# Loads of projections, context keys and position keys issued one Block earlier, semaphores cleared after the expert weights

## The edit

SyncE gets a part in `l0_ffn_weights`: it issues the four projection matrices (64 KB each), the context keys (256 KB) and the position keys (128 KB) there, in that order. In `l0_ffn_up` those six issues are gone, and the clearing of the semaphores comes after the issues of the biases and of the experts' weights, ahead of the wait for `zeroed`.

```diff
@@ -748,6 +748,13 @@
     top_row, pair_spread = m.ps[4][0:1, 0:P], m.ps[5][:, 0:2]
     with nc.Block() as block:
 
+        @block.sync
+        def _(sp):
+            for k, w in enumerate((m.Wq, m.Wk, m.Wv, m.Wo)):
+                sp.dma_start(m.proj_raw[:, k, :], w).then_inc(m.proj_loaded, 16)
+            sp.dma_start(m.CT[:, :], m.ctx_t[:, 0:OWN * P]).then_inc(m.ctx_loaded, 16)
+            sp.dma_start(m.pos_k_raw[:, :, :], m.pos_k.rearrange("t s d -> s t d")).then_inc(m.pos_k_loaded, 16)
+
         @block.vector
         def _(dve):
             dve.tensor_scalar(m.dn_diag[:, :], m.ident[:, :], m.dn_scale[:, 0:1], None, ALU.mult).then_inc(sm.quantized, 1)
@@ -865,12 +872,6 @@
 
         @block.sync
         def _(sp):
-            for sem in m.fresh:
-                sp.sem_clear(sem)
-            sp.dma_start(m.pos_k_raw[:, :, :], m.pos_k.rearrange("t s d -> s t d")).then_inc(m.pos_k_loaded, 16)
-            sp.dma_start(m.CT[:, :], m.ctx_t[:, 0:OWN * P]).then_inc(m.ctx_loaded, 16)
-            for k, w in enumerate((m.Wq, m.Wk, m.Wv, m.Wo)):
-                sp.dma_start(m.proj_raw[:, k, :], w).then_inc(m.proj_loaded, 16)
             sp.dma_start(m.proj_bias[:, 0:1], m.bq.unsqueeze(1)).then_inc(m.proj_bias_loaded, 16)
             sp.dma_start(m.proj_bias[:, 1:2], m.bk.unsqueeze(1)).then_inc(m.proj_bias_loaded, 16)
             sp.dma_start(m.bv_rows[:, :], m.bv.partition_broadcast(P)).then_inc(m.proj_bias_loaded, 16)
@@ -878,6 +879,8 @@
             sp.dma_start(m.W1_sb, m.W1.rearrange("e d h -> d e h")).then_inc(m.moe_loaded, 16)
             for e in (0, 4):
                 sp.dma_start(m.W2_sb[:, e:e + 4], m.W2[e:e + 4].rearrange("e (c p) d -> p e c d", p=P)).then_inc(m.moe_loaded, 16)
+            for sem in m.fresh:
+                sp.sem_clear(sem)
             sp.wait_ge(m.fw.zeroed, 1)
             for p in range(2):
                 sp.dma_start(m.pos_v[p * S:(p + 1) * S, :, p * DH1:(p + 1) * DH1], m.pos_v_in.rearrange("t s d -> s t d")).then_inc(m.pos_loaded, 16)
```

## What the kernel has to compute

```python
def _L0_ffn_ref(x, clip_x, clip_down, w_gate, w_up, w_down):
    xq = _act_fake_quant(x, clip_x[0])
    gate = jnp.einsum('bsh,ih->bsi', xq, _weight_fake_quant(w_gate))
    up = jnp.einsum('bsh,ih->bsi', xq, _weight_fake_quant(w_up))
    h = _act_fake_quant(jax.nn.silu(gate) * up, clip_down[0])
    return jnp.einsum('bsi,hi->bsh', h, _weight_fake_quant(w_down))

def _L1_xattn_ref(query, key, value, pos_k, pos_v, mask, Wq, bq, Wk, bk, Wv, bv, Wo, bo):
    q, k, v = proj(query, Wq, bq), proj(key, Wk, bk), proj(value, Wv, bv)
    A = jnp.einsum('bhtd,bhsd->bhts', q, k)
    Brel = jnp.einsum('bhtd,tsd->bhts', q, pos_k)
    scores = (A + Brel) / math.sqrt(DK)
    ...
    x = jnp.einsum('bhts,bhsd->bhtd', attn, v)
    x = x + jnp.einsum('bhts,tsd->bhtd', attn, pos_v)
    return x.transpose(0, 2, 1, 3).reshape(b, -1, F) @ Wo.T + bo

x = x + jnp.tanh(g_xattn[0]) * _L0_xattn_ref(_layernorm(x), ctx_1024, ctx_1024, ...)
x = x + jnp.tanh(g_ffn[0]) * _L0_ffn_ref(_layernorm(x), ...)
x = x + jnp.tanh(g_xattn[1]) * _L1_xattn_ref(_layernorm(x), ctx_1024, ctx_1024, ...)
x = x + jnp.tanh(g_ffn[1]) * _L1_ffn_ref(_layernorm(x), ...)
```

## Baseline

| | before |
|---|---|
| time, median of 3 runs | 351.29 us (351.08 to 356.2) |
| the profiled execution's own time | 350.94 us |
| span of the slowest core in it (core 5) | 349.2 us |
| spans of cores 0 to 7 | 344.4, 345.9, 337.5, 341.0, 340.0, 349.2, 342.8, 339.5 us |
| busy share of the span | PE 72%, DVE 68%, ACT 51%, POOL 32% |
| 161.0 to 163.6 us | PE busy 0.69 us, DMA share 0.00 |
| 173.2 to 176.4 us | PE busy 0.00, DVE 3.17, ACT 1.09, POOL 1.28 us, DMA share 0.54 |
| 176.4 to 201.0 us | PE busy 14.56, DVE 20.87, ACT 14.15, POOL 7.57 us, DMA share 0.77 |

### One profiled run, no edit

The page is one execution under the profiler, slowest core; times in us unless marked ns, Lnnn a source line. Parts: engine busy times, 40 slices in busy tenths (PEclk is TensorE's granted clock), DMA queues, the critical chain, the costliest instruction groups (busy, mean ns, idle before and its releaser), DMA issues. The chain is left out here.

```text
span 349.2 us, 4754 instructions; the slowest of 8 cores (337.5 to 349.2 us)
## 1 busy us (share of the span) xinstructions
PE 252.4 (72%) x1522; PEld 192.7 (55%) x1522; DVE 235.8 (68%) x550; ACT 178.2 (51%) x393; POOL 113.3 (32%) x153
## 2 busy tenths in 40 slices
PE   0689956699797985015567275797889369999976
PEld 0689853588686874013132042552479337888854
DVE  4799779877888786973969978721920253876750
ACT  1159850377579778425957381450531116757520
POOL 8781041204355525516634100875000000012130
PEclk9999999999999899556986558558955565999995
DMA  3989732100000000000558742198203200600000
GB/s 101 305 185 144 196 108 65 30 2 0 2 0 3 0 1 0 0 3 1 65 169 282 94 82 41 42 202 184 56 2 39 23 1 2 245 0 0 2 0 30
DMA packets 53892, 23.61 MB, mean 68 GB/s; under 512 B 41284, under 2 KB 49324, under 8 KB 53564
## 3 DMA queue, kind: packets, MB, share of 16 engines
q1 hardware_dynamic: 53580, 23.32, 30.1%
q10 hardware_dynamic: 288, 0.00, 0.0%
HBM read 20.09 MB, written 3.23 MB: 67 GB/s over the span
## 5 line engine op out<-in xcount | busy, mean ns | idle before, releaser
L607 PEld LDWEIGHTS banks<-values,c_t 128*128 128x128 f32 x256 | 34.3, 197 | 12.3 <-DVE c_t L417 8.2
L1550 POOL TENSOR_TENSOR KT<-KT,stage_xt 128x512 f32<-128x512 f32 x7 | 9.0, 1290 | 90.2 <-DVE stage_xt L1582 90.2
L607 PE MATMUL banks<-values,c_t 128*128 128x68 f32 x256 | 33.8, 275 | 5.6 <-DVE c_t L417 5.4
L591 PE MATMUL banks<-q_masked,k_pad 128*128 128x256 f32 x128 | 37.5, 421 | 0.0
L417 DVE TENSOR_TENSOR c_t<-banks,decay 128x512 f32<-128x512 f32 x32 | 21.9, 690 | 10.9 <-PE banks L607 6.5
L1634 ACT ACTIVATE W_raw<-banks,b_cols 128x512 f32<-128x512 f32 x32 | 21.1, 685 | 11.1 <-PE banks L1656 9.5
L591 PEld LDWEIGHTS banks<-q_masked,k_pad 128*128 128x128 f32 x128 | 24.1, 208 | 2.7 <-issue 0.3
L684 ACT ACTIVATE decay<-banks 128x512 f32<-128x512 f32 x32 | 19.0, 597 | 12.2 <-PE banks L598 11.9
L252 POOL TENSOR_TENSOR values<-C,value_mean 64x1024 f32<-64x1024 f32 x8 | 15.5, 1936 | 28.5 <-DVE value_mean L322 27.9
L694 ACT ACTIVATE hsq<-banks 64x128 f32<-64x128 f32 x64 | 17.4, 271 | 11.4 <-PE banks L607 10.8
L562 PE MATMUL banks<-gate_w,C 128*128 128x16 f32 x64 | 14.3, 372 | 11.6 <-DMA C<-in_ctx_t_dram 11.6
(11 more groups left out here) (334 smaller groups left out, 674.9 us busy)
## 6 DMA issues: line engine op xcount, KB each, us to landing
X<-in_x_dram SPq DMA_DIRECT2D x4, 512.0 KB, 9.3
C<-in_ctx_t_dram SPq DMA_DIRECT2D x4, 512.0 KB, 10.0
k_pad<-in_ctx_t_dram SPq DMA_DIRECT2D x4, 512.0 KB, 10.5
C<-in_ctx_v_dram SPq DMA_DIRECT2D x4, 512.0 KB, 8.4
W_raw<-in_W_dram SPq DMA_DIRECT2D x1, 2048.0 KB, 14.0
rel_dram<-C SPq DMA_DIRECT2D x8, 256.0 KB, 3.6
W_raw<-rel_dram SPq DMA_DIRECT2D x8, 256.0 KB, 6.3
C<-weight_dram SPq DMA_DIRECT2D x2, 1024.0 KB, 5.9
```

What stands on the lines that cost most here:

```text
L591: ins = pe.matmul(banks[n % SCORE_BANKS].rearrange("p (k c s) -> p k c s", k=MASKS, c=2)[:, :, c, :], m.k_pad[:, 2 * n + c].rearrange("p r ...
L607: ins = pe.matmul(banks[6 + n % 2][:, 4 * W * k:4 * W * (k + 1)], m.c_t[n % 2][:, P * k:P * (k + 1)], tile[:, k], start=True, stop=True)
```

## On the chip

The edit saved 1.1% of the run time.

| | before | after |
|---|---|---|
| median time | 351.59 us (349.19 to 357.59, 14 runs) | 347.38 us (343.85 to 350.51, 14 runs) |
| ratio after to before | | 0.9886, 95% interval 0.9846 to 0.9927 |
| the profiled execution's own time | 350.94 us | 348.98 us |
| span of its slowest core | 349.2 us (core 5) | 347.3 us (core 3) |

A forecast was written before the change was run, and what follows sets the result against it. The prediction took the round of TensorE, ScalarE and VectorE through the feed-forward's eight groups, with one 3.33 us hole, as the bound. 351.3 - 3.1 = 348.2, rounded to 348.4 us; range 346.6 to 351.0.

The forecast's parts named there:

- The bound: Feed-forward's eight groups: the round of TensorE, ScalarE and VectorE bounds, with one hole, TensorE's 3.33 us wait for the projections.
- That the new issues fit the weights' Block: SyncE's six issues take about 3 us from about 155.4, done near 158.5; the Block's last work is at 160.36.
- The strongest way to a slower kernel: Weights' Block: position keys' issue held twice 3.95 us, every engine waits 5.7 us, about 353.9 us; slower by over 2%: 0.02.
- The size: Feed-forward on core 5: closing the hole removes VectorE's 3.13 us idle, so the path sheds about 3.1 us.
- the other cores lose less than core 5: Across cores: the others lose less than core 5's 3.1 us, so 348.2 was rounded to 348.4 us.
- A step left out of the sum: Feed-forward's end: SyncE's last issue, ended at 200.13, comes forward by at least the hole and holds no barrier.

## Review

### Why the prediction was right, and where its sum fell short

The main cause of the gain is that TensorE no longer stops for the four projection matrices. Before, it stood 0.8 to 4.1 us, by core, in front of their transposes, and the groups of the feed-forward behind them stood with it; after, it stands on no core, and the Block's mean fell from 39.16 to 36.51 us. The forecast was 348.4 us, within 346.6 to 351.0, and 347.38 was measured. The kernel with the projections alone made late again gave the wait back (4.2 to 7.5 us), the Block rose to a mean of 42.56 us, on each core by that wait and 0.3 to 0.6 us more, and the time to 353.99 us, against 347.38 for the change and 351.59 for the kernel before.

- **The bound: right.** The forecast took the round of TensorE, ScalarE and VectorE with one hole in it for the bound. With the hole closed by three different programs of SyncE (the change, only the clears late, only the loads early) the Block takes 36.36 to 36.59 us on all 24 cores measured. Before, it took 37.66 to 41.15 us.
- **That the new issues fit the weights' Block: right.** They were forecast at about 3 us of a Block of about 5. On core 5 they took 3.4 us, since one projection's issue took 0.91 us and not 0.43, and the Block stayed at 5.28 us. Over the eight cores they took 2.9 to 4.5 us, so the margin was thinner than forecast: on core 3 SyncE was done only 0.5 us ahead of VectorE. The strongest way to a slower kernel, a SyncE held in that Block for 5.7 us, is a real mechanism, but it needs another order and cost less: with the position keys issued first, the Block grew from 5.28 to between 5.87 and 7.76 us. In the order of the change the held issue is the first bias, which nobody waits for.
- **The size: the right sign, the term a little small.** The forecast took 3.1 us off the path, from VectorE's idle on core 5; that core's Block fell by 40.21 - 36.51 = 3.70 us. A second piece, which the sum did not have, accounts for the rest. VectorE's scaling of `bo_rows` took 0.90 us before, in company of a GpSimd multiplication, and 0.27 after, with GpSimd idle. The timeline of core 5 before:

```profile
182.88 1.27 POOL L982 TENSOR_TENSOR h_other<-up,silu 128x512 f32<-128x512 f32 x1 [0.59 <-ACT up L965]
...
183.32 0.90 DVE L922 TENSOR_SCALAR bo_rows<-bo_rows,tanh_g 128x128 f32<-128x128 f32 x1
```

  and after:

```profile
176.41 1.27 POOL L985 TENSOR_TENSOR h_other<-up,silu 128x512 f32<-128x512 f32 x1 [0.64 <-ACT up L968]
...
178.01 0.27 DVE L925 TENSOR_SCALAR bo_rows<-bo_rows,tanh_g 128x128 f32<-128x128 f32 x1
```

  3.13 + 0.63 = 3.76 against 3.70 measured. The VectorE operation of before ends at 184.22, just behind GpSimd's at 184.15. The Trainium skill, in "SBUF — State Buffer", section "Who interferes with whom", says that VectorE in a 2-port mode, which `tensor_scalar` can enter, and GpSimd exclude each other for a whole instruction, and that the one that issues first goes first. The trace agrees here, with 0.90 us beside and 0.27 us alone. The two came together whenever the projections were late: the operation took 0.90 or 0.91 us on all 16 cores of the kernel before and of the one with the projections alone late, and 0.27 or 0.28 us on all 32 of the four others.

  Nor does each microsecond of TensorE's wait cost VectorE one. On cores 2 and 4 TensorE waited 1.2 and 1.0 us and VectorE did not idle for that silu at all; on core 6 it idled 3.88 us for a wait of 4.1. On the mean of the eight cores that idle was 1.46 us; with 0.64 us of the `bo_rows` operation and 0.46 us of the next step it makes 2.56 of the 2.65 us by which the Block fell. The forecast also had the other cores lose less than core 5; core 6 lost more, 4.59 us.
- **A step left out of the sum.** The forecast said that SyncE's last issue would come forward and hold no barrier, and put nothing in the sum for it, from one core where VectorE's end came last. On three of the eight cores SyncE's last issue ended the Block instead, and VectorE idled 1.35 to 1.70 us there and not 0.32. That 1.0 to 1.4 us went too. It did not need the clears moved: with them at the head of the Block and the loads early, VectorE's idle at the end was 0.32 or 0.33 us on every core.
- **From the Block to the time: not settled in full.** The Block's mean gain is 2.65 us, 3.7 on the core that was slowest in the profile before; the time fell by 4.0 us, with 2.6 to 5.4 in the interval. Both Block figures fit the interval. The rest is not put down to the change. The kernel before itself had a median of 351.59 us beside the change and 349.97 us when it was run again later; against those later runs moving only the clears gave 2.3 us and moving only the loads 2.6 us, with the same Block as the change. A gain of the Block's 2.65 us lies in all three intervals, and that the forecast of 348.4 came within about 1 us of 347.38 is partly luck. The slowest core is not the same one: in the profile after it is core 3, which began the weights' Block at 160.84 us where the seven others began between 151.97 and 154.71, ahead of anything that was changed. And behind the feed-forward's Block a core took 141 to 145 us after and 142 to 148 before; with only the loads moved, whose median time is that of the change, it took 142 to 149. So no reading of one core's span is worth more than the stage's own length.

### What to carry to other kernels

Look for loads whose first consumer sits in the middle of an in-order engine program, and take the worst core's wait and not only the profiled one's: here it was 0.8 to 4.1 us by core. First ask what the issuing engine does ahead of them; moving housekeeping behind the urgent issues gave as much here as moving the issues into the Block before. Put last the transfer that holds the next issue: with the position keys ahead of five other loads, SyncE kept all engines in the short Block 0.6 to 2.5 us longer.

### What the runs showed of the hardware

- A DMA issue on SyncE mostly took 0.33 to 0.62 us when nothing held it, and 0.71 to 0.77 us for half of W2. Of the six new issues in the weights' Block one or two took longer on most cores, up to 1.57 us. The issue behind the 128 KB of position keys was held 1.6 to 5.4 us whichever load it was, the 256 KB of context keys (2.6 to 5.4) or the 0.5 KB of a bias (1.6 to 4.5), so a small load is held too. The hold passes with time: with the clears between them, 7 to 8 us after the position keys' issue, the same bias's issue took 0.34 us. An issue behind W1 and half of W2 was held 8.9 to 11.7 us by core.
- The clears were not free: SyncE passed 5.4 us between its last W2 issue, which ended at 176.94, and the next issue at 182.32 on core 5 after.
- TensorE's clock made the stop dearer. From TensorE's restart to VectorE's next multiplication it took 3.88 us on core 0 of before, where the granted clock over the transposes was 0.50, the level of 1.2 GHz, and 3.00 us on core 7, where it was 1.00, that of 2.4 GHz:

```profile
171.94 1.11 PE L1012 MATMUL banks<-ident,proj_raw 128*128 128x128 f32 x4 [0.75 <-DMA proj_raw<-in_Wo_dram]
...
175.82 0.75 DVE L900 SCALAR_TENSOR_TENSOR h_other<-banks,gu_scale,silu 128x512 f32<-128x512 f32 x1 [0.55 <-ACT silu L963]
```

  and on core 7:

```profile
171.62 0.66 PE L1012 MATMUL banks<-ident,proj_raw 128*128 128x128 f32 x4 [1.44 <-DMA proj_raw<-in_Wo_dram]
...
174.62 0.75 DVE L900 SCALAR_TENSOR_TENSOR h_other<-banks,gu_scale,silu 128x512 f32<-128x512 f32 x1 [0.36 <-ACT silu L963]
```

  So core 0 lost more of VectorE's time by half the wait. Core 5 also took 3.88 us at 0.50, with gate and up products of 0.63 us against 0.38; by these rows about 0.9 of its 3.13 us of idle is the clock's, an estimate. TensorE had stood still ahead of the transposes on all three cores, 0.75, 1.44 and 3.33 us, and why two of them were at the lower level is not shown.
